# Side-wide stack loads, and a reordered attention step, in a two-layer kernel

**Profile.** One profiled execution on the slowest core, in us unless ns is written; L12 is line 12 of the kernel. 1 busy time (PEld: TensorE's weight loads), 2 busy tenths in 40 slices (PEclk: granted clock), 3 DMA queues, 4 the chain that ended last, 5 costly groups with the idle time before them and its releaser, 6 DMA issues. The chain is left out here.

```text
span 959.7 us, 26447 instructions
## 1 busy us (share of the span) xinstructions
PE 767.0 (80%) x10923; PEld 503.1 (52%) x10923; DVE 603.4 (63%) x1402; ACT 482.2 (50%) x966; POOL 266.0 (28%) x590
## 2 busy tenths in 40 slices
PE   6539699999999999999764857999999595027990
PEld 3216366666666666665343754666665354024770
DVE  3737388888888888887364123676777644772444
ACT  4608378878787878787632334434343322001222
POOL 2528233333333333333304534000000000005531
PEclk9658699999999999999975887999999798557996
DMA  5311231111111111100085124400000002201104
GB/s 185 134 69 68 105 114 57 53 51 55 49 54 52 54 50 54 43 4 4 4 258 153 38 67 156 142 1 2 2 1 1 0 1 70 65 0 38 40 25 142
DMA packets 39559, 59.12 MB, mean 62 GB/s; under 512 B 10340, under 2 KB 21293, under 8 KB 39440
## 3 DMA queue, kind: packets, MB, share of 16 engines
q1 hardware_dynamic: 36320, 51.47, 16.5%
q0 software_dynamic: 2304, 4.74, 1.9%
q10 hardware_dynamic: 816, 1.23, 0.4%
HBM read 42.09 MB, written 15.07 MB: 60 GB/s over the span
## 5 line engine op out<-in xcount | busy, mean ns | idle before, releaser
L860 DVE CUSTOM_DVE_ANT_0 junk<-row,rest 128x1024 bf16<-128x1024 f32 x256 | 312.8, 1224 | 96.3 <-PE row L403 80.7
L644 ACT ACTIVATE prob<-score 128x512 f32<-128x512 f32 x512 | 277.4, 598 | 112.5 <-PE score L403 112.3
L403 PE MATMUL score<-stack 75*32 75x128 bf16 (+3 forms) x3840 | 184.6, 299 | 23.2 <-DMA stack<-neg_rows 12.8
L517 PE MATMUL out_ps<-prob,v_aug 128*32 128x256 f32 x2048 | 162.0, 385 | 1.5 <-POOL prob L771 1.4
L403 PE MATMUL row<-stack 72*32 72x512 bf16 x1928 | 156.1, 386 | 0.2
L403 PEld LDWEIGHTS score<-stack 75*32 75x32 bf16 x3840 | 108.2, 97 | 79.4 <-issue 26.0
L771 POOL TENSOR_SCALAR_AFFINE_SELECT prob<-prob 128x128 f32<-128x128 f32 x256 | 77.7, 304 | 226.9 <-ACT prob L644 222.0
L517 PEld LDWEIGHTS out_ps<-prob,v_aug 128*32 128x32 f32 x2048 | 71.8, 110 | 37.0 <-issue 2.7
L403 PEld LDWEIGHTS row<-stack 72*32 72x32 bf16 x1928 | 59.5, 98 | 17.7 <-issue 2.0
L1490 PE MATMUL up_ps<-rows_t,up_w 128*128 128x320 f32 (+1 forms) x192 | 62.0, 449 | 6.0 <-ACT o_src L1554 3.4
L1776 POOL MEMSET ones<- 128x128 bf16 x2 | 0.4, 204 | 231.7 <-POOLq L1217 212.4
(11 more groups left out here) (305 smaller groups left out, 1055.4 us busy)
## 6 DMA issues: line engine op xcount, KB each, us to landing
stack<-parts_dram SPq DMA_DIRECT2D x192, 96.0 KB
parts_dram<-prob SPq DMA_DIRECT2D x12, 256.0 KB, 3.0
parts_dram<-spare SPq DMA_DIRECT2D x12, 256.0 KB, 3.8
results<-x_tok SPq DMA_DIRECT2D x12, 256.0 KB, 3.7
up_w<-in_L_ffn_w_dram SPq DMA_DIRECT2D x1, 2048.0 KB, 9.7
rows<-x_tok SPq DMA_DIRECT2D x8, 256.0 KB, 3.5
y<-results SPq DMA_DIRECT2D x8, 256.0 KB, 4.0
up_w<-in_L_ffn_wg_dram SPq DMA_DIRECT2D x1, 2048.0 KB, 10.6
```

Source lines behind the costliest of these rows:

```text
L403: last = pe.matmul(out[c:c + 32, :], keys[:, c:c + 32], queries, start=True, stop=True)
L517: last = pe.matmul(out_ps[32 * c:32 * c + 32, h // 2 * (S // 4):(h // 2 + 1) * (S // 4)], v_aug[g % 3][:, t, h, :], moving[:, :, c, :], st ...
L644: act.activation(prob[:, t, w * HALF:(w + 1) * HALF], score[n % NS][:, :], ACT.Exp).then_inc(exped, 1)
L860: dve.tensor_tensor_reduce(junk[:, slot % 2, :], row[slot % 2][:, :], rest[:, S - P - t * P:2 * S - P - t * P], 1.0, LOWEST, ALU.mult, ALU ...
```

**Starting point.**

| what | us |
| --- | --- |
| time, median of 3 (lowest to highest) | 955.69 (954.72 to 956.01) |
| profiled execution, its time and its span | 961.13, 959.7 |
| TensorE matmuls busy in the span | 767.0 (80%) |
| first row unit, first score unit, last score unit (us from the start) | 36.92, 68.48, 472 |
| 140 to 440 us: weight loads of turns waiting for VectorE; turns waiting for GpSimd's parts | 16.3 in 24 waits; 5.1 in 24 |
| SyncE issues the 12 loads of the second half of pairs 0 and 1 | from 49.43, for 8.92 |
| SyncE issues `neg_rows` of heads 0, 1 and 2 | from 58.40, 75.22, 91.70 |
| SyncE issues 20 loads between those of heads 1 and 2 | from 76.76, for 14.89 |

**Computes.**

```python
qh, kh, vh = heads(q), heads(k_rec), heads(v_rec)
scores = clip(einsum('bhqd,bhkd->bhqk', qh, kh) * scale, -CLAMP, CLAMP)
decay = exp(-0.01 * 0.01 * abs(idx[:, None] - idx[None, :]))
attn = softmax(clip(scores * decay[None, None], -CLAMP, CLAMP), axis=-1)
x = layernorm(x + einsum('bhqk,bhkd->bhqd', attn, vh) @ Wo)
# then: a routed FFN, linear attention with a gated MLP, a second routed FFN
```

**Modification.** A load now fills all 72 rows of one half and side of a pair: two transfers where there were six. `parts_dram` has a new order for it: the part is folded into an axis of 24 rows beside the dimension. A query row is read three times in a row, the block of 24 key rows three times after one another. The stores write that order. The first loads are issued behind all stores of the first half; `store_neg(1)` moves behind all loads of pair 2, and in the loop the `neg_rows` sit after the second and the third of four loads. On TensorE only a `row` unit stays ahead of the weighted values; turns go behind them. The last weighted values of a group of four heads are taken in step 1 in place of 2, and the next group's first tiles in steps 3 to 7.

```diff
@@ -102,25 +102,18 @@
 LOWEST = -3.0e38
 
 
-def load_block(sp, dram, stack, pair, half, side, k, loaded):
-
-    at, h = k * NPART * HD, 2 * (pair % 2)
-    group = pair // 2
+def load_side(sp, dram, stack, pair, half, side, loaded):
+
+    h, group = 2 * (pair % 2), pair // 2
+    rows = dram["parts"][side, half, group, :, h:h + 2, :]
     if side == 0:
-        rows = dram["parts"][0, half, :, group, :, h:h + 2, :]
+        rows = rows.unsqueeze(1).to_broadcast([NPART * HD, NPART, 2, S])
     else:
-        rows = dram["parts"][1, half, k, group, :, h:h + 2, :].unsqueeze(0).to_broadcast([NPART, HD, 2, S])
-    sp.dma_start(stack[at:at + NPART * HD, half, side, h:h + 2, :], rows).then_inc(loaded, 16)
-
-
-def load_pair(sp, dram, stack, pair, half, loaded):
-
-    for side in range(2):
-        for k in range(NPART):
-            load_block(sp, dram, stack, pair, half, side, k, loaded)
-
-
-LOADS = 2 * NPART
+        rows = rows.unsqueeze(0).to_broadcast([NPART, NPART * HD, 2, S])
+    sp.dma_start(stack[0:KR, half, side, h:h + 2, :], rows).then_inc(loaded, 16)
+
+
+LOADS = 2
 LEAD = 15
 NEG_LAG = 2
 VERDICT_AT = 5
@@ -226,17 +219,19 @@
 
             return m > 0 and m % GH == 0
 
+        def closes_at(m):
+
+            return 1 if leads_group(m) or m == NH else 2
+
         def weighs_at(step):
 
             m, t = step // SB, step % SB
             if t < 2:
-                return [("tile", m - 1, SB - 2 + t)] if m else []
-            if leads_group(m):
-                tiles = {4: (0, 1), 5: (2, 3), 6: (4,), 7: (5,)}.get(t, ())
+                order = [("tile", m - 1, SB - 2 + t)] if m else []
             else:
-                tiles = (t - 2,)
-            order = [("tile", m, tile) for tile in tiles] if m < NH else []
-            if t == 2 and m:
+                tiles = {3: (0, 1), 4: (2,), 5: (3,), 6: (4,), 7: (5,)}.get(t, ()) if leads_group(m) else (t - 2,)
+                order = [("tile", m, tile) for tile in tiles] if m < NH else []
+            if m and t == closes_at(m):
                 order.append(("late", m - 1, 1))
             if t == SB - 1 and m < NH:
                 order.append(("late", m, 0))
@@ -271,8 +266,16 @@
         def store_parts(sp, b, half, side, k, done):
 
             sp.wait_ge(part[b][k], 2 * half + side + 1)
-            sp.dma_start(dram["parts"][side, half, k, b * (NG // B):(b + 1) * (NG // B), :, :, :].rearrange("g r h t -> (g r h) t"),
-                         parts[b][half][:, side, k, :]).then_inc(done, 16)
+            send_part(sp, b, half, side, k, done)
+
+        def send_part(sp, b, half, side, k, done):
+
+            rows = dram["parts"][side, half, b * (NG // B):(b + 1) * (NG // B), :, :, :]
+            if side == 0:
+                rows = rows[:, k * HD:(k + 1) * HD, :, :].rearrange("g r h t -> g (r h) t")
+            else:
+                rows = rows.rearrange("g (r k) h t -> (g r) k h t", k=NPART)[:, k, :, :]
+            sp.dma_start(rows, parts[b][half][:, side, k, :]).then_inc(done, 16)
 
         @block.sync
         def _(sp):
@@ -286,22 +289,22 @@
             for k in range(1, NPART):
                 store_parts(sp, 0, 0, 0, k, kept[0][k])
             store_parts(sp, 0, 0, 1, 0, kept[1][0])
-            for k in range(NPART):
-                sp.wait_ge(kept[0][k], 16)
-            for k in range(NPART):
-                load_block(sp, dram, stack[0], 0, 0, 0, k, stacks_in[0][0])
             for k in range(1, NPART):
                 store_parts(sp, 0, 0, 1, k, kept[1][k])
-            for k in range(NPART):
-                sp.wait_ge(kept[1][k], 16)
-                load_block(sp, dram, stack[0], 0, 0, 1, k, stacks_in[0][0])
-            load_pair(sp, dram, stack[0], 1, 0, stacks_in[0][1])
+            for side in range(2):
+                for k in range(NPART):
+                    sp.wait_ge(kept[side][k], 16)
+                load_side(sp, dram, stack[0], 0, 0, side, stacks_in[0][0])
+            for side in range(2):
+                load_side(sp, dram, stack[0], 1, 0, side, stacks_in[0][1])
             for side in range(2):
                 for k in range(NPART):
                     store_parts(sp, 0, 1, side, k, stored[0])
             sp.wait_ge(stored[0], FILL * 16)
             for pair in range(2):
-                load_pair(sp, dram, stack[0], pair, 1, stacks_in[1][pair])
+                for side in range(2):
+                    load_side(sp, dram, stack[0], pair, 1, side, stacks_in[1][pair])
+
             def store_neg(m):
 
                 tile, h = of_head(m)
@@ -310,21 +313,20 @@
                     sp.dma_start(tile[KR:KR + NPART, half, 0, h, :].rearrange("k (t c) -> k t c", c=P),
                                  neg_rows[:, m % 2, :]).then_inc(neg_in[m % 2], 16)
 
-            def fill_block(pair, n, units):
-
-                half, side, k = n // (2 * NPART), n // NPART % 2, n % NPART
+            def fill_side(pair, n, units):
+
+                half, side = n // 2, n % 2
                 if units:
                     sp.wait_ge(scored, units)
-                load_block(sp, dram, stack[pair // 2 % 2], pair, half, side, k, stacks_in[half][pair % 4])
+                load_side(sp, dram, stack[pair // 2 % 2], pair, half, side, stacks_in[half][pair % 4])
 
             store_neg(0)
             sp.wait_ge(rows_set, 2)
-            for n in range(2 * FILL):
-                if n == 4:
-                    store_neg(1)
-                fill_block(2, n, 0)
-            for n in range(2 * FILL):
-                fill_block(3, n, 0)
+            for n in range(4):
+                fill_side(2, n, 0)
+            store_neg(1)
+            for n in range(4):
+                fill_side(3, n, 0)
             store_neg(2)
             for k in range(FILL):
                 store_parts(sp, 1, 0, k // NPART, k % NPART, stored[1])
@@ -332,18 +334,18 @@
                 if pair == 2:
                     sp.wait_ge(late_part2, 4)
                     for k in range(FILL):
-                        side, n = k // NPART, k % NPART
-                        sp.dma_start(dram["parts"][side, 1, n, NG // B:NG, :, :, :].rearrange("g r h t -> (g r h) t"),
-                                     parts[1][1][:, side, n, :]).then_inc(stored[1], 16)
+                        send_part(sp, 1, 1, k // NPART, k % NPART, stored[1])
                 if pair == 5:
                     sp.wait_ge(stored[1], 2 * FILL * 16)
-                for n in range(2 * FILL):
-                    if n in (4, 10):
-                        m = 2 * pair + (n + 2) // 6
+                for n in range(4):
+                    if n in (2, 3):
+                        m = 2 * pair + n - 1
+                        if n == 3 and pair + 3 < PAIRS:
+                            fill_side(pair + 3, 2, 2 * UNITS * pair + 12)
                         if m < NH:
                             store_neg(m)
-                    if pair + 3 < PAIRS:
-                        fill_block(pair + 3, n, 2 * UNITS * pair + 3 * n)
+                    if n != 2 and pair + 3 < PAIRS:
+                        fill_side(pair + 3, n, 2 * UNITS * pair + 3 * n + (9 if n == 3 else 0))
             for n in range(2):
                 sp.wait_ge(neg_in[n], NH // 2 * 32)
             for half in range(2):
@@ -538,20 +540,21 @@
                         score_unit(m, t, part)
                     if t % 4 == 3:
                         score_late(m, t // 4)
-                for kind, n in slots_at(step):
-                    if kind == "row":
-                        row_unit(n)
-                    elif kind == "neg":
+                slots = list(slots_at(step))
+                if slots and slots[0][0] == "row":
+                    row_unit(slots.pop(0)[1])
+                for kind, head, n in weighs_at(step):
+                    if kind == "tile":
+                        weigh(head, n)
+                    else:
+                        weigh_late(head, n)
+                for kind, n in slots:
+                    if kind == "neg":
                         turn_neg(n)
                     elif kind == "out":
                         turn_out(n)
                     else:
                         add_extents()
-                for kind, head, n in weighs_at(step):
-                    if kind == "tile":
-                        weigh(head, n)
-                    else:
-                        weigh_late(head, n)
 
         @block.scalar
         def _(act):
@@ -654,7 +657,7 @@
                     late_first_part(step - 1)
                 if 6 <= step < 10:
                     late_second_part(step - 6)
-                if t == 2 and (leads_group(m) or m == NH):
+                if t == 1 and (leads_group(m) or m == NH):
                     g = m // GH - 1
                     act.wait_ge(weighted, weighed_at["late", m - 1, 1] + 1)
                     if g:
@@ -2242,7 +2245,7 @@
 
         for i in range(2):
             mem[f"returned{i}"] = sem(f"returned{i}")
```

(6 more changed lines are left out.)

**Outcome.** New time over old: 0.988, so faster.

The change made the kernel faster, by less than half of what was forecast: 946.18 us median of 4 (940.97 to 955.72) against 955.85 us (954.72 to 957.34), a ratio of 0.988 with a 95% interval of 0.9834 to 0.9925 (a ratio can differ a little from the quotient of the two medians, here and below). Timed again with the last of the experiments, twelve executions, it was 947.61 against 951.01 us: 0.9949 (0.9926 to 0.9973).

What follows compares the result with a forecast made beforehand. The DMA queue was taken to bound the kernel up to 120 us, then TensorE, stopping at each turn. Gains at first score, head 2 and turns, less some 3 us for slower query stores, made 25 us: 931 us (919 to 943).

Steps and rivals of the forecast that it cites:

- The sign: Whole kernel: the change was predicted to be faster with chance 0.93, same 0.03, slower 0.04.
- The slower query stores cost 3 us: DMA queue: six query stores put 240 KB on their engines against 96, making neg_rows of heads 3 and 5 late.
- The first score 5 us sooner: Before the first score: loads take 9.3 us in place of 14.8 at 26 GB/s an engine; score some 5 us sooner.
- Head 2 without its 9.55 us, and some 4 us of half rate: Before head 2: neg_rows no longer wait for twenty issues; 9.55 us idle goes, with about 4 us of half-rate stretch.
- Turns behind the weighted values, 0.4 us a head, 10 in all: TensorE's stop at each turn: about 0.4 us hidden for each of 29 heads, of which 10 us were counted.
- Engines by a common divisor of the leading extents: DMA transfers: engines divide both sides' leading extents; query load 12, key load 3, query store 4, key store 16.
- the rival, by the number of rows: DMA transfers: engines go by rows (24 to 3, 72 to 9), stores stay fast, 922 us; chance 0.2.
- The way to slower that the prediction named: Query stores on 4 engines hold back every neg_rows until 140 us, TensorE at half rate after each stall: 965 us.

Runs made afterwards that it cites:

- the repetition: The changed kernel itself, with nothing altered, timed and profiled again beside the last experiments: 947.61 us, ratio 0.9949 to the kernel before.

**Why the prediction was wrong.**

The forecast was 931 us (919 to 943), 25 us off; measured were 10 us off (946.18 against 955.85). The sign was right and so was the rule from which the transfers were priced. **The main cause of the measured outcome: the gain is that of TensorE's order (alone it took 942.49 us against 952.13), while the new transfers, which end the stall before head 2, lose all of that again because query stores now go over 4 DMA engines of 16 (alone the transfers took 955.93 us, 0.3% slower).** With each query store cut into four of 32 rows, and nothing else changed, the kernel took 930.41 us in place of 947.61.

- **The slower query stores cost 3 us, by late `neg_rows` (the negated maxima that a head's first score waits for) of heads 3 and 5: this is the step that failed; they cost some 17 us.** That is the 947.61 less 930.41 of the kernel with the stores cut, and it is most of what the forecast missed by. The prediction had the effect (240 KB on each of the stores' engines in place of 96) and both places, and the size of neither cost. At heads 3 and 5 it cost 12.5 us in the profile: from the turn of head 3 to that of head 4 took 19.07 us against 12.94, and from head 5 to head 6 19.54 against 13.20 (19.67 and 20.77 in the repetition). The stalls themselves are 3.65 and 3.60 us; the rest is mostly half rate behind them (a granted clock of 0.50 from 116 to 124 and from 150 to 154 us), which the prediction counted as a gain at head 2 and left out as a loss here. The other cost, before the first score, it put at nothing; that is the next step.
- **The first score 5 us sooner: wrong by the same step, 0.45 us later.** It said that the loads before the first score take 9.3 us in place of 14.8 (240 KB at 26 GB/s an engine are 9.2), and counted them from the same start. Issue of those loads to first score did shrink, from 19.05 us (49.43 to 68.48) to 15.28 us (53.65 to 68.93), 3.8 us of the 5.5. But they start behind the stores, and a store landed after 7.7 us in place of 3.0. So the first row unit came 2.2 us later and the loads went out 4.2 us later. With the query stores cut the loads went out at 42.34 us and the first score came at 57.28. Nor did 26 GB/s an engine hold where many engines ran: that is the 78 GB/s of 3 engines, but in the windows with 12 busy (three key loads in place of one) they moved 177 GB/s, 15 an engine.
- **Head 2 without its 9.55 us, and some 4 us of half rate: right.** From the turn of head 2 to that of head 3 took 11.36 us against 24.49, 13.1 us less. It was reached with the new transfers; neither the turns alone (8.79 us of stall left) nor the full order alone (6.72 us left) did it.
- **Turns behind the weighted values, 0.4 us a head, 10 in all: nearly right.** Over the 23 heads from the turn of head 8 to that of head 31 it was 11.89 us a head against 12.23, 7.8 us in all, and the order alone was worth 9.6 us of the time. The turns are all of it that can be measured: 0.9912 of the time alone, and 0.9988 for the earlier closing of a group alone.
- **Engines by a common divisor of the leading extents: right, and the rival, by the number of rows, wrong.** The key load of 72 rows with a leading broadcast of 3 shows a share of 0.19 (3 of 16), and three loads of 24 rows without it show 0.76 (12 of 16) and bring the changed kernel to 930.10 us. The query stores, leading extent 4, show a share of 0.25 to 0.27 (4 of 16), and the key stores behind them 0.92 from 44 to 47 us. The Trainium skill, "DMA: Bandwidth & Descriptors", in its rules for kernel authors, says that a leading zero-stride broadcast of c copies confines a DMA to at most c engines; the trace agrees, with 0.19 for c = 3.

That wider key loads bring as much as wider query stores (930.10 and 930.41 us) does not make the key loads a rival cause of the loss, since they used 3 engines before as well; it shows that the two add up in one queue, and that relief of either shortens the same backlog.

The tail does not belong in the account. A mask of GpSimd took 3.97 us (3.22 before) beside four maxima of VectorE back to back, and TensorE waited 2.17 us for it where it had waited 1.42; but from the last turn to the last output the two profiles of the changed kernel took 22.36 and 19.71 us against 19.82 before.

The way to slower that the prediction named, 965 us through stores that hold back everything until 140 us, did happen in kind: the turn of head 6 was 3.0 us behind the kernel before. It was given back by the turns. The number of transfers, the change's headline, hardly counts: with the query stores cut and no leading broadcast in the key loads, four loads for a pair's half took 917.82 us and six took 919.62.

**What to carry to other kernels.**

Before merging transfers, write down the leading extent of both sides and how many engines it leaves, for the stores that a new layout reshapes as well as for the loads that it serves. Then walk one queue's backlog from the first store on, since a slower store delays every load that waits for it, and price each stall with the half-rate stretch behind it. A merged transfer with a leading broadcast of 3 can be worth less than three that have none: 947.61 us against 930.10 here. And profile the same kernel twice before a stretch of a few us is put down to the change.

**What the runs showed of the hardware.**

- The query stores cut into four and the key loads without the leading broadcast gave 917.82 us together, against 930.41 and 930.10 for either: 29.8 us less than the changed kernel, where the two alone gave 17.2 and 17.5. More engines do not bring their full share: 3 engines moved 78 GB/s, 12 moved 177. Why was not tried.
- Four maxima of VectorE over SBUF tiles, back to back, hold back GpSimd until the last has ended: a mask of 128x128 took 3.97 us and ended 0.15 us behind it (3.22 us and again 0.15 in the kernel before), while VectorE's maxima kept their 1.2 us. Beside the row units' maxima, which read one of their two inputs from PSUM, it took 0.29. The Trainium skill, "GPSIMD Engine Reference", in its specifications, has GpSimd's SBUF interfaces shared with VectorE, with contention when VectorE has two SBUF inputs; the trace agrees, and spreading the maxima brought the masks to 0.29 to 0.76 us.
- The granted clock in the changed kernel is at the lower of its two levels (1.2 of 2.4 GHz; 0.50 in the windows) from 36 to 80 us, with TensorE idle from 58 to 69 us before the first score. It is 1.00 ahead of the stalls before heads 3 and 5, fell as the first of them ended and 1 us behind the second, and is 0.50 from 116 to 124 and from 150 to 154 us. How long it stays low varies: from the first score to the turn of head 2 took 19.7 us in the kernel before, 21.0 with only the closing of groups changed, 22.4 in the changed kernel and 22.2 with the transfers alone. Behind one and the same wait of 2.17 us in the tail a group of eight matmuls took 1.08 us in some profiles and 0.64 in others. Why was not tried.
